# Every third tile of the early part transposed by VectorE, with blocked columns and earlier running sums, in a graph layer

**Profiler page.** How to read it: one execution, slowest core, us unless ns; L and a number is a source line. 1 busy time by engine, 2 the same in 40 slices (tenths; PEclk the granted TensorE clock), 3 DMA queues, 4 the chain that set the end, 5 groups by cost and what they waited for, 6 DMA issues and landing times.

```text
span 2797.6 us, 49570 instructions
## 1 busy us (share of the span) xinstructions
PE 2732.6 (98%) x13404; PEld 2256.8 (81%) x13404; DVE 2329.4 (83%) x4184; ACT 1443.9 (52%) x2418; POOL 1055.2 (38%) x1197
## 2 busy tenths in 40 slices
PE   8599999999999999999999999999999999999998
PEld 2488888888888888888888888888888888888876
DVE  8777777777777777777777777799999999999997
ACT  9355555555555555555555555544444444444444
POOL 4654444445444544544544444421111111111110
PEclk9799999999999999999999999999999999999999
DMA  5577777777777777777765555576667766777775
GB/s 176 194 249 242 242 243 245 244 243 242 242 244 243 247 243 242 240 241 234 228 209 196 186 186 186 190 230 206 205 210 211 209 210 208 207 212 204 204 202 149
DMA packets 297937, 611.64 MB, mean 219 GB/s; under 512 B 59101, under 2 KB 134618, under 8 KB 297747
## 3 DMA queue, kind: packets, MB, share of 16 engines
q1 hardware_dynamic: 180818, 319.44, 33.4%
q10 hardware_dynamic: 56976, 153.63, 18.5%
q0 software_dynamic: 60096, 138.08, 17.7%
HBM read 411.76 MB, written 254.67 MB: 238 GB/s over the span
## 4 chain that ended last, share of the span: by engine, by line
PE 70%; DVE 12%; DMA 6%; issue 5%; SPq 2%; DVEq 1%; ACT 0%; ACTq 0%; POOL 0%; POOLq 0%
PE o_ps L928 28%; PE o_ps L930 14%; PE o_ps L933 14%; PE o_ps L934 7%; PE z_ps L918 7%; DMA pieces_t<-z_t 6%; DVE yo_t L806 3%; DVE yo_t L813 3%; SPq L358 2%; DVE z_t L782 2%; DVE z_ps L791 2%; DVE yo_t L809 1%; DVE less_mean L820 0%; DVE rstd L826 0%; DVE shift L828 0%
## 5 line engine op out<-in xcount | busy, mean ns | idle before, releaser
L928 PE MATMUL o_ps<-w_parts,zh_t 128*128 128x512 f32 x4692 | 1499.7, 400 | 7.7 <-DVE yo_t L809 6.9
L928 PEld LDWEIGHTS o_ps<-w_parts,zh_t 128*128 128x128 f32 x4692 | 859.9, 190 | 203.3 <-issue 16.0
L543 ACT CAST zh_t<-z_ps 128x768 fp32r<-128x768 f32 x391 | 313.0, 801 | 1244.2 <-PE z_ps L918 811.6
L930 PE MATMUL o_ps<-w_parts,zh_t 128*128 128x512 f32 x2346 | 928.1, 396 | 0.0
L933 PE MATMUL o_ps<-w_parts,zl_t 128*128 128x512 f32 x2346 | 841.0, 395 | 0.0
L444 POOL DMA_INDIRECT g_t<-window_sums,sum_ring x391 | 407.1, 1041 | 1124.9 <-issue 441.1
L797 DVE TENSOR_TENSOR zl_t<-z_ps,zh_t 128x768 fp32r<-128x768 f32 x391 | 373.9, 956 | 366.9 <-ACT zh_t L543 366.2
L934 PE MATMUL o_ps<-w_parts,zl_t 128*128 128x256 f32 x2346 | 656.4, 280 | 0.0
L930 PEld LDWEIGHTS o_ps<-w_parts,zh_t 128*128 128x128 f32 x2346 | 441.0, 188 | 108.6
L933 PEld LDWEIGHTS o_ps<-w_parts,zl_t 128*128 128x128 f32 x2346 | 440.0, 188 | 105.5
L934 PEld LDWEIGHTS o_ps<-w_parts,zl_t 128*128 128x128 f32 x2346 | 441.2, 188 | 18.0
(11 more groups left out here) (102 smaller groups left out, 1087.0 us busy)
## 6 DMA issues: line engine op xcount, KB each, us to landing
x_t<-in_x_dram SPq DMA_DIRECT2D x343, 384.0 KB, 3.8
out_dram<-yo_t ACTq DMA_DIRECT2D x343, 384.0 KB
window_sums<-a_t SPq DMA_DIRECT2D x256, 384.0 KB, 3.3
pieces_t<-z_t SPq DMA_DIRECT2D x588, 96.0 KB, 3.4
x_t<-in_x_dram SPq DMA_DIRECT2D x48, 336.0 KB, 3.9
out_dram<-yo_t ACTq DMA_DIRECT2D x48, 336.0 KB
g_t<-window_sums,sum_ring POOLq DMA_INDIRECT x391, 4.5
h_t<-in_x_dram,source_ring POOLq DMA_INDIRECT x256, 4.8
```

The costliest lines, as they stand in the source:

```text
L928: nc.tensor.matmul(wide, zh_t[:, k, c, :], part[:, c, 0:WIDE], start=(c == 0 and part is w_hi), stop=False)
L930: nc.tensor.matmul(both, zh_t[:, k, c, :], w_parts[:, c, :, WIDE:D], start=(c == 0), stop=False)
```

**Old kernel.**

| what | value |
|---|---|
| median time (lowest to highest) | 2800.61 us (2799.34 to 2800.91) |
| profiled execution, its time | 2799.61 us |
| profiled execution, its span | 2797.6 us |
| PE (TensorE matmul) busy | 2732.6 us, 98% |
| DVE (VectorE) busy | 2329.4 us, 83% |
| ACT (ScalarE) busy | 1443.9 us, 52% |
| POOL (GpSimd) busy | 1055.2 us, 38% |
| granted TensorE clock, mean | 0.992 |
| pieces_t<-z_t transfers | 588 of 96 KB, 3.4 us from issue to landing |

**Computes.**

```python
deg = segment_sum(ones, dst)              # with the self loops
norm = rsqrt(deg)[src] * rsqrt(deg)[dst]
h = x @ W                                 # W is 768 x 768
out = segment_sum(h[src] * norm[:, None], dst) + b
x = layernorm(x + out, axis=-1)
```

**Patch.** Of the first 244 tiles those with t % 6 equal to 2 or 5 (81 of them) are now transposed by VectorE as the tiles from 244 on are. Running sums are made 12 steps ahead in place of 10 (the first four steps, in place of the first two, sum two windows each), and the gathers for them run 15 ahead in place of 13. The order of the contraction index changes: chunk c of W is now rows c*128 to c*128+127, TensorE transposes adjacent columns of z_t in place of every sixth one, and for a tile that VectorE transposes z is written by four instructions of 192 columns, each in blocks of 32, so that the block transpose reads adjacent words of pieces_t.

```diff
--- before.py
+++ after.py
@@ -22,11 +22,12 @@
 UNROLL = 6
 LEAD = 6
 FIRST_READS = (5, 6)
-SCAN_AHEAD = 10
-GATHER_AHEAD = 13
+EXTRA = 4
+SCAN_AHEAD = 8 + EXTRA
+GATHER_AHEAD = 11 + EXTRA
 BLOCK = 32
 SWITCH = 244
-TURNED = ()
+TURNED = (2, 5)
 WINDOWS = 256
 FAR = 1 << 17
 
@@ -290,8 +291,8 @@
 
         def scanned(t):
 
-            if t.first < 2:
-                return [Tile(0, SCAN_AHEAD - 2 + 2 * t.first + k) for k in range(2)]
+            if t.first < EXTRA:
+                return [Tile(0, SCAN_AHEAD - EXTRA + 2 * t.first + k) for k in range(2)]
             return [t + SCAN_AHEAD] if (t + SCAN_AHEAD).exists(WINDOWS) else []
 
         read = []
@@ -331,7 +332,7 @@
             sp.dma_start(edge_list[EDGES:EDGES + WINDOWS, :].rearrange("(p k) e -> p (k e)", p=P), far_edge[:, :]
                          ).then_inc(list_out, 16)
             sp.wait_ge(consts, 3)
-            sp.dma_start(w_raw[:, :, :], w.rearrange("(p c) n -> p c n", p=P)).then_inc(w_in, 16)
+            sp.dma_start(w_raw[:, :, :], w.rearrange("(c p) n -> p c n", p=P)).then_inc(w_in, 16)
             sp.dma_start(bias[:, :], b.partition_broadcast(P)).then_inc(b_in, 16)
             for k in range(HR):
                 sp.dma_start(h_t[:, k, :], zeros[:, :]).then_inc(ring_zeroed, 16)
@@ -366,7 +367,7 @@
                 for j in scanned(t):
                     store_sums(j)
 
-            for k in range(SCAN_AHEAD - 2):
+            for k in range(SCAN_AHEAD - EXTRA):
                 store_sums(Tile(0, k))
             steps(sp, step, TILES - 3)
 
@@ -485,16 +486,20 @@
                 gather_edges(Tile(0, 7))
                 pool.wait_ge(sum_index_ready, 1)
                 pool.sem_inc(paced, 1)
-                for k in range(3):
-                    gather_sums(Tile(0, k), taken)
-                    gather_edges(Tile(0, 8 + 2 * k))
-                    if 9 + 2 * k < GATHER_AHEAD:
-                        gather_edges(Tile(0, 9 + 2 * k))
+                gather_sums(Tile(0, 0), taken)
+                gather_sums(Tile(0, 1), taken)
+                gather_edges(Tile(0, 8))
+                gather_edges(Tile(0, 9))
+                gather_sums(Tile(0, 2), taken)
+                gather_edges(Tile(0, 10))
 
                 def step(t):
                     if (t + 3).exists(TILES):
                         gather_sums(t + 3, taken)
-                    if (t + GATHER_AHEAD).exists(WINDOWS):
+                    if t.first < EXTRA:
+                        gather_edges(Tile(0, 11 + 2 * t.first))
+                        gather_edges(Tile(0, 12 + 2 * t.first))
+                    elif (t + GATHER_AHEAD).exists(WINDOWS):
                         gather_edges(t + GATHER_AHEAD)
 
                 steps(pool, step, TILES - 4, POOL_LOOPS)
@@ -779,9 +784,18 @@
                 dve.wait_ge(x_in[t.slot(XR)], landed(t, XR))
                 dve.wait_ge(g_in[t.slot(GR)], 16 * (t.round(GR) + 1))
                 at_least(dve, zt_ready, (t - 2).n + 1)
-                dve.scalar_tensor_tensor(out=z_t[:, t.slot(2), :], in0=g_t[:, t.slot(GR), :],
-                                         scalar=sum_scale[:, bass.ds(t.n, 1)], in1=x_t[:, t.slot(XR), :],
-                                         op0=ALU.mult, op1=ALU.add).then_inc(z_ready, 1)
+                rows, sums, z = x_t[:, t.slot(XR), :], g_t[:, t.slot(GR), :], z_t[:, t.slot(2), :]
+                if not by_blocks(t):
+                    dve.scalar_tensor_tensor(out=z, in0=sums, scalar=sum_scale[:, bass.ds(t.n, 1)], in1=rows,
+                                             op0=ALU.mult, op1=ALU.add).then_inc(z_ready, 1)
+                    return
+                rows, sums = (a.rearrange("p (c q i) -> p q c i", q=PARTS, c=KC) for a in (rows, sums))
+                z = z.rearrange("p (q c i) -> p q c i", q=PARTS, c=KC)
+                for q in range(PARTS):
+                    ins = dve.scalar_tensor_tensor(out=z[:, q, :, :], in0=sums[:, q, :, :],
+                                                   scalar=sum_scale[:, bass.ds(t.n, 1)], in1=rows[:, q, :, :],
+                                                   op0=ALU.mult, op1=ALU.add)
+                ins.then_inc(z_ready, 1)
 
             def turn(t):
 
@@ -789,7 +803,7 @@
                 dve.wait_ge(pieces_in[k], 16 * PARTS * (use + 1))
                 at_least(dve, zl_ready, (t - 2).n + 1)
                 dve.transpose(z_flat[t.slot(2)].rearrange("p (c j s) -> p s c j", c=KC, s=PARTS),
-                              pieces_t[:, k, :].rearrange("p (s j c) -> p s c j", s=PARTS, c=KC)).then_inc(zt_ready, 1)
+                              pieces_t[:, k, :].rearrange("p (s c j) -> p s c j", s=PARTS, c=KC)).then_inc(zt_ready, 1)
 
             def z_low(t):
                 k = t.slot(2)
@@ -915,7 +929,7 @@
                 if t.off > 0 and by_blocks(t - 1):
                     pe.wait_ge(zt_ready, t.n)
                 for c in range(KC):
-                    ins = nc.tensor.transpose(z_flat[t.slot(2)][:, c * P:(c + 1) * P], z_t[:, t.slot(2), c:D:KC], ident[:, :])
+                    ins = nc.tensor.transpose(z_flat[t.slot(2)][:, c * P:(c + 1) * P], z_t[:, t.slot(2), c * P:(c + 1) * P], ident[:, :])
                 ins.then_inc(zt_ready, 1)
 
             def multiply(t):
```

**Outcome.** The edit cost 1.3% of the run time.

The changed kernel took 2835.81 us (median; 2832.93 to 2838.22), the kernel before 2800.76 us (2799.34 to 2801.28): a ratio of 1.0126, 95% interval 1.0108 to 1.0143, so 35 us slower. The prediction was 2742 us.

What follows compares the result with a forecast made beforehand. TensorE was taken as the bound until tile 244, with VectorE almost a second bound behind it. 2800.6 - 57 (freed TensorE work) + 5 (stalls) - 6 gives 2742 us, range 2705 to 2795.

Steps and rivals of the forecast that it cites:

- Each turned tile frees TensorE of 0.70 us, 81 of them 57 us: Below tile 244: 7.10 us a tile, TensorE's transposes taking about 0.70 us; 81 turned tiles save 57 us, all on the path.
- VectorE may wait a microsecond or two, TensorE loses 5 us by it: At turned tiles below 244: VectorE has room on average, may wait briefly for four transfers of 3.4 us; 5 us taken off.
- The transpose loses at least 0.4 us once it reads adjacent words: VectorE's block transpose, 1623 ns for 768 elements reading every sixth word, gets at least 0.4 us shorter reading adjacent ones.
- Four writes of z cost 0.3 to 0.4 us more: VectorE behind tile 244: four writes of 192 elements, about 0.33 us each, cost 0.3 to 0.4 us over the old one.
- Behind tile 244 0 to 15 us gained: Behind tile 244, where VectorE is almost a second bound: dearer z writes against a cheaper transpose together gain 0 to 15 us.
- TensorE's transposes perhaps a few microseconds: TensorE's own transposes read adjacent words too, which gains perhaps a few microseconds more.
- Running sums made up to four steps sooner change little: The running sums made up to four steps sooner are the same work and change little.
- The strongest way to the other side, 2826 us: Transpose stays at 1.62 us (51 us lost behind tile 244), late pieces stall TensorE 32 us, against 57; slower: chance 0.10.

**Why the prediction was wrong.**

The forecast was 2742 us, 59 less than before; measured were 2835.8, 35 more. The main cause: below tile 244 VectorE, which does its list in order, waits for the transfers that deal out z of a turned tile (its pieces), 3.5 us each time from 400 to 1400 us, and this wait stands ahead of the additions that free TensorE's accumulators. With only the block transpose of those tiles (the turn) and its wait moved behind the additions, the same work took 2708.9 us, 127 us less, and TensorE, idle for 74 of 1200 us and at a granted clock of 0.98 before the move, was always busy at 1.00 after it.

Step by step:

- "Each turned tile frees TensorE of 0.70 us, 81 of them 57 us": right in size for a turned tile, and "all of it on the path" held only once the turn was moved. Then a tile took 6.74 us, against 6.97 with no early tile turned: 0.23 us a tile, 0.68 us a turned tile. But the two whole kernels are 42 us apart (2751.2 and 2708.9), not 55; TensorE idled 13 of 280 us from 120 to 400 us with the turned tiles, and 4 without. That TensorE's busy time in the changed kernel lies just 57 us under that before is luck: it fell by 43.5 us through the other parts of the change (2732.6 to 2689.1 with no early tile turned) and by 50.6 through the turned tiles (to 2638.5 with the turn moved), and with the turn ahead of the additions it is 37.1 longer (2675.6).
- "VectorE may wait a microsecond or two, TensorE loses 5 us by it": this step failed. The average room on VectorE (308 of 400 us busy) told nothing of the order inside a step. z of the turned tile is ready at 1010.70 us, its four transfers are issued until 1013.3 us, and they land at 1019.3 us, 6.6 us from the start of the last issue. The profile before gave 3.4 us from issue to landing, but that was the median of tiles behind 244, where hardly any rows are gathered. With the row gathers made to move nothing the wait fell to 0.8 us. One stall took 2.00 us of TensorE at 1019.9 us, and a pair of matmuls behind it took 0.98 us in place of 0.63. The two halves (late pieces, a wait in order) were in the prediction, with 5 us for them; they cost 127.
- "The transpose loses at least 0.4 us once it reads adjacent words": right, 1623 to 988 ns, though the reason given, "twice the cost per element of its neighbours", was misread: the rows have 1623 against 1009 ns, 1.6 times. The Trainium skill (SBUF — State Buffer, the section on the DMA port swizzle) says that each access that goes on to a new 16-byte line pays a penalty. Every sixth float is 24 bytes on, and the trace agrees, with 1623 ns before and 988 after, where the output pattern stayed as it was.
- "Four writes of z cost 0.3 to 0.4 us more": right, 1.40 us for the four against 1.01 for one.
- "Behind tile 244 0 to 15 us gained": right to within a microsecond, 6.41 to 6.30 us a tile, 147 tiles, 16 us.
- "TensorE's transposes perhaps a few microseconds": too little. The product starts 0.57 us behind the first transpose and not 0.71. With no early tile turned a tile took 6.97 us against 7.10, which is 34 us over 244 tiles.
- "Running sums made up to four steps sooner change little": failed, and they are made two steps sooner, 12 ahead in place of 10. With the sums put back to 10 ahead and all else as changed the kernel took 2794.5 us, 41 us less, with a wait of 3.1 us in place of 3.5. While the turn is in the way, whatever makes its pieces later is on the path. How the sooner sums do that isn't settled. With no early tile turned they cost nothing that can be seen: 49 us were gained, and the two gains above, 34 and 16 us, account for them.
- "The strongest way to the other side, 2826 us": near in number and wrong in kind. 51 of its 83 us were a slow transpose, which didn't come; its stall of 0.4 us a turned tile was some 1.4 us of idle TensorE (74 us for 54 turned tiles from 400 to 1600 us) and a busy time longer by 32 us.

The account in whole kernels: the new column order, four writes and sooner sums, without turned tiles, 2800.6 to 2751.2 (-49); turned tiles with the turn late in the step, to 2708.9 (-42); the turn ahead of the additions, to 2835.8 (+127). The wait comes with the turned tiles and not with the rest of the change: with them alone added to the kernel before it was 2.7 us a turned tile, and the time 2848.8 us.

The Trainium skill (DMA: Bandwidth & Descriptors, Queues, rings and completion order) says that a DMA engine goes round the queues it has work for and takes a whole packet, several descriptors, from one before it turns to the next. If packets hold as many rows in either queue, the pieces, in rows of 768 bytes, would get the smaller share beside rows of 3 KB. The traces show the lateness (6.6 us at one tile, against a median of 3.4) and that the moved rows cause it; no run here shows the rule itself.

**What to carry to other kernels.**

Before work is moved to an engine with room on average, write down its step in order and mark each wait on a transfer with what stands behind it: a wait ahead of work that frees another engine's buffer can be on that engine's path, and here the place in the step was worth 127 us. Take a transfer's landing time from the stage in which it will run, with that stage's traffic, not from a quieter one. Then look for the latest place in the step at which the result is still in time, and put the wait there.

**What the runs showed of the hardware.**

- A block transpose of 128x768 floats took 1623 ns reading every sixth word and 988 ns reading adjacent ones. By the same change the product behind six TensorE transposes started 0.14 us sooner.
- Soon behind a 2.00 us gap a pair of matmuls took 0.98 us, which takes 0.63 us elsewhere; the mean granted clock was 0.98 with such gaps and 1.00 without (the two levels are 1.2 and 2.4 GHz). From 400 to 1600 us the matmuls were busy for 32 us longer than at the pace of the kernel without gaps; a clock of 0.98 would make an estimated 24 us of it.
- Both kernels whose row gathers moved nothing ran 1% faster also where no rows are gathered (1928 and 1924 matmuls in 400 us against 1907). This is unexplained.
- Two of the kernels with the wait in the way scatter, 2789 to 2820 us and 2831 to 2865 us, against 2706.6 to 2710.7 us with the turn moved. The changed kernel itself, which has the wait too, stayed within 2832.9 to 2838.2 us.
